# Adaptive-norm attention and expert kernel: PSUM banks of the head re-planned, norm affine folded into the projections

**Profile.** How to read it: one execution, slowest core, us unless ns; L and a number is a source line. 1 busy time by engine, 2 the same in 40 slices (tenths; PEclk the granted TensorE clock), 3 DMA queues, 4 the chain that set the end, 5 groups by cost and what they waited for, 6 DMA issues and landing times.

```text
span 306.4 us, 3710 instructions
## 1 busy us (share of the span) xinstructions
PE 274.7 (90%) x1156; PEld 216.0 (70%) x1156; DVE 213.2 (70%) x349; ACT 143.5 (47%) x221; POOL 143.1 (47%) x99
## 2 busy tenths in 40 slices
PE   3868547969889899999999999999999999999995
PEld 2636434857768667788888788787888888888883
DVE  2999897996588998899857767626455454455452
ACT  4524623523552446974354467544544444544420
POOL 1492475797144445474536234443444443344400
PEclk9967957996999999999999999999999999999999
DMA  7940001001035444445455354347454555445101
GB/s 239 393 176 1 0 0 51 2 0 51 4 103 143 142 112 158 150 116 182 154 171 171 91 168 114 87 134 238 146 144 147 166 171 164 141 138 198 60 1 70
DMA packets 18352, 37.51 MB, mean 122 GB/s; under 512 B 2944, under 2 KB 4736, under 8 KB 18208
## 3 DMA queue, kind: packets, MB, share of 16 engines
q1 hardware_dynamic: 17424, 35.95, 37.5%
q10 hardware_dynamic: 912, 1.38, 1.3%
HBM read 36.20 MB, written 1.11 MB: 122 GB/s over the span
## 4 chain that ended last, share of the span: by engine, by line
PE 59%; DVE 24%; issue 4%; POOL 4%; ACT 3%; DMA 3%; SPq 0%; DVEq 0%; POOLq 0%; ACTq 0%
PE bank L386 19%; PE bank L395 19%; PE bank L387 19%; DVE xtok L785 3%; DVE run L859 2%; DVE stats L733 2%; DMA xtok<-in_x 2%; DVE run L810 1%; DVE xtok L772 1%; DVE act_l L983 1%; DMA cwide<-crows 1%; DVE bank L971 1%; DVE run L862 1%; PE bank L481 1%; DVE bank L976 1%
## 5 line engine op out<-in xcount | busy, mean ns | idle before, releaser
L280 POOL TENSOR_TENSOR wl<-stage,wh 128x768 fp32r<-128x768 f32 x50 | 95.4, 1909 | 117.9 <-ACT wh L587 117.9
L386 PE MATMUL bank<-hh,wh 128*128 128x512 f32 x200 | 80.2, 401 | 4.1 <-POOL wl L280 2.0
L387 PE MATMUL bank<-hh,wl 128*128 128x512 f32 x200 | 79.2, 396 | 0.0
L659 ACT ACTIVATE act_h<-bank 128x512 fp32r<-128x512 f32 x50 | 29.9, 598 | 84.3 <-DVE bank L976 77.6
L395 PE MATMUL bank<-hl,wh 128*128 128x512 f32 x200 | 62.9, 396 | 0.0
L971 DVE TENSOR_TENSOR bank<-bank,cwide 128x512 f32<-128x512 f32 x44 | 30.7, 697 | 36.8 <-PE bank L395 35.3
L983 DVE TENSOR_TENSOR act_l<-bank,act_h 128x512 fp32r<-128x512 f32 x50 | 34.2, 684 | 23.9 <-ACT act_h L659 23.8
L386 PEld LDWEIGHTS bank<-hh,wh 128*128 128x128 f32 x200 | 37.6, 188 | 14.8 <-POOL wl L280 3.3
L395 PEld LDWEIGHTS bank<-hl,wh 128*128 128x128 f32 x200 | 37.5, 188 | 9.0
L387 PEld LDWEIGHTS bank<-hh,wl 128*128 128x128 f32 x200 | 37.6, 188 | 8.3
L587 ACT ACTIVATE wh<-stage 128x768 fp32r<-128x768 f32 x50 | 41.9, 841 | 0.0
(11 more groups left out here) (118 smaller groups left out, 315.2 us busy)
## 6 DMA issues: line engine op xcount, KB each, us to landing
stage<-in_tiles SPq DMA_DIRECT2D x50, 384.0 KB, 3.4
cwide<-crows SPq DMA_DIRECT2D x40, 128.0 KB, 3.5
cwide<-crows SPq DMA_DIRECT2D x8, 224.0 KB, 3.4
cwide<-crows SPq DMA_DIRECT2D x8, 192.0 KB, 3.6
qkv<-in_aw SPq DMA_DIRECT2D x5, 256.0 KB, 5.8
cwide<-crows SPq DMA_DIRECT2D x8, 160.0 KB, 3.4
xT<-in_xT SPq DMA_DIRECT2D x1, 1024.0 KB, 11.0
outT<-xT ACTq DMA_DIRECT2D x4, 256.0 KB, 2.9
```

The costliest lines, as they stand in the source:

```text
L280: pool.tensor_tensor(wl[:, r % RING, :], stage[:, r % STAGE, 0:WCOLS], wh[:, r % RING, 0:WCOLS], ALU.subtract).then_inc(wl_ready, 1)
L386: pe.matmul(out, wts_h[k], x_h[k], start=first and k == 0, stop=False)
L387: pe.matmul(out, wts_l[k], x_h[k], start=False, stop=False)
L659: act.activation(act_h[:, r % 3, :], u_ps[r % len(u_ps)][:], ACT.Copy).then_inc(acth_ready, 1)
```

**Timings so far.**

- median of 3 runs: 307.99 us (307.47 to 308.22)
- the profiled execution: 308.18 us, span 306.4 us
- TensorE (PE) matmul busy: 274.7 us, 90% of the span
- DVE busy: 213.2 us, 70%
- ScalarE (ACT) busy: 143.5 us, 47%
- GpSimd (POOL) busy: 143.1 us, 47%
- chain that ended last: PE 59%, DVE 24%, issue 4%, POOL 4%, ACT 3%, DMA 3%

**Computes.**

```python
mod = (silu(c) @ wmod).reshape(2, 6, 1, 256)
sa, ca, ga, sb, cb, gb = (mod[:, i] for i in range(6))     # ga, gb: kept at least 0.25 from zero
h = layernorm(x) * (1 + ca) + sa

# attention: layernorm again, then pooled by cumulative sums along the tokens
h = (h - mean(h)) * rsqrt(var(h) + 1e-5) * ln_g + ln_b
q, k, v = h @ Wq.T + bq, h @ Wk.T + bk, h @ Wv.T + bv
qw = exp((q @ Wqa.T + bqa) / 16);   qw = qw / cumsum(qw, axis=1)
mixed_keys = cumsum(qw * q, axis=1) * k
kw = exp((mixed_keys @ Wka.T + bka) / 16);   kw = kw / cumsum(kw, axis=1)
x = x + ga * (cumsum(kw * mixed_keys, axis=1) * v)

# experts: 16 routed (6 of them weigh in for each token) and a shared one
h = layernorm(x) * (1 + cb) + sb
combine = top6(softmax(h @ gate_w.T)), made to sum to 1
y = sum over e of combine[:, e] * ((silu(h @ g_e.T) * (h @ u_e.T)) @ w2_e.T) + shared expert
x = x + gb * y
```

**Patch.**

- Every group of the head gets a PSUM bank by name (HEAD_BANK) in place of a ring of six, and the groups k0, k1, x0, x1 of batch 0 are never copied out (STAYS): DVE reads them, and v0 and v1, in their banks. The modulation's row products are read in their banks too, and the first norm of batch 0 writes into banks 2 and 3. A cumulative sum takes an idle PSUM bank as its second, unused operand.
- The second norm's scale ln_g goes into the rows of Wq, Wk and Wv (ScalarE, two copies: rounded and full), and its shift ln_b goes through the same weights into the biases (12 one-column matmuls, turned_bias). The z groups come out of PSUM without an affine.
- ScalarE normalizes half of the tiles of batch 0's second norm and all four of batch 1's.
- In batch 0's pooling DVE no longer splits the reciprocal in halves, and GpSimd no longer multiplies by keys or values or adds to x; DVE does these. The third norm of batch 0 is taken in two parts of two tiles, straight from PSUM.
- The order of groups changes: qa0 and qa1 come ahead of k0 and k1, the last modulation comes right behind k1, and batch 1's k groups come ahead of ka0.
- LEAD goes from 2 to 3: the weights of a step are split three steps ahead.

```diff
-LEAD = 2
+LEAD = 3
...
+NORMED = (PROJ["q"], PROJ["k"], PROJ["v"])
...
-HEAD = [(0, n) for n in ("z0", "z1", "q0", "q1", "k0", "qa0", "qa1", "k1")]
-HEAD += [(1, n) for n in ("z0", "z1")] + [(0, n) for n in ("v0", "v1", "ka0", "ka1")]
-HEAD += [(1, n) for n in ("k0", "k1", "q0", "q1", "v0", "v1")] + [(0, n) for n in ("x0", "x1")]
+HEAD = [(0, n) for n in ("z0", "z1", "q0", "q1", "qa0", "qa1", "k0", "k1")]
+HEAD += [(1, n) for n in ("z0", "z1", "k0", "k1")] + [(0, n) for n in ("ka0", "ka1", "v0", "v1")]
+HEAD += [(1, n) for n in ("v0", "v1", "q0", "q1")] + [(0, n) for n in ("x0", "x1")]
 HEAD += [(1, "qa0"), (1, "qa1"), (0, "n0"), (0, "n1"), (0, "router")]
+STAYS = [(0, n) for n in ("k0", "k1", "x0", "x1")]
+HEAD_BANK = {(0, "z"): 6, (0, "q"): 0, (0, "qa"): 6, (0, "k"): 2, (1, "z"): 4, (1, "k"): 4, (0, "ka"): 6, (0, "v"): 0,
+             (1, "v"): 4, (1, "q"): 4, (0, "x"): 2, (1, "qa"): 4, (0, "n"): 6, (0, "router"): 3}
...
             def key_product(b, m):
-                product(b, m, kprod, [(mk_split, KD * b + m + 1), (group_out, NTH[b, f"ka{m}"])], qkv[b][:, 1, m, :])
+                product(b, m, kprod, [(mk_split[m], b + 1), (group_out, OUT[b, f"ka{m}"])], qkv[b][:, 1, m, :])
             def proj_low(j):
                 pool.wait_ge(awh_ready, j + 1)
-                pool.tensor_tensor(awl[:, j].rearrange("p k c -> p (k c)"), aw[:, j, :],
+                full = scaled[j] if j in NORMED else aw[:, j, :]
+                pool.tensor_tensor(awl[:, j].rearrange("p k c -> p (k c)"), full,
                                    awh[:, j].rearrange("p k c -> p (k c)"), ALU.subtract).then_inc(awl_ready, 1)
             def split_q(b, m):
-                pool.wait_ge(group_out, NTH[b, f"q{m}"])
+                pool.wait_ge(group_out, OUT[b, f"q{m}"])
                 pool.tensor_tensor(mxl[:, m, :], qkv[b][:, 0, m, :], mxh[:, m, :], ALU.subtract).then_inc(q_split, 1)
-            def weigh(nth, x, m, c):
+            def split_mixed():
+                pool.wait_ge(mk_full, 1)
+                pool.tensor_tensor(mxl[:, 0, :], qkv[0][:, 1, 0, :], mxh[:, 0, :], ALU.subtract).then_inc(mk_split[0], 1)
...
-            inverse_std(0, 0)
-            inverse_std(1, 0)
...
                 proj_low(PROJ[name])
-            split_q(0, 0)
-            inverse_std(1, 1)
+            inverse_std(1, 2, of_batch[1])
             for m in range(KD):
                 query_product(0, m)
-            weigh(1, 0, 0, whole)
-            split_z(0)
-            weigh(2, 0, 1, HALF[0])
-            mix(1, 0, 0, whole).then_inc(mk_ready[0], 1)
-            mix(2, 0, 1, HALF[0]).then_inc(mk_ready[1], 1)
-            split_z(1)
-            for s in range(LEAD - 1):
-                weight_low(s, s)
+            for k in range(KD):
+                split_z(k)
+            for m in range(KD):
+                weigh(m + 1, 0, m)
+            weight_low(0, 0)
+            split_mixed()
+            weight_low(1, 1)
             for m in range(KD):
                 key_product(0, m)
-            weigh(3, 1, 0, whole)
-            weigh(4, 1, 1, HALF[0])
-            attend(3, 0, whole)
-            attend(4, 1, HALF[0])
...
+            weight_low(2, 2)
+            for c in HALF:
+                weigh(4, 1, 1, c)
             for m in range(KD):
...
+            def turned_bias():
+                pe.wait_ge(vec_in, 16)
+                for i, j in enumerate(NORMED):
+                    pe.wait_ge(aw_in[j], 16)
+                    for m in range(KD):
+                        o = BIAS_COL + i * KD + m
+                        for k in range(KD):
+                            ins = pe.matmul(row_ps[3][:, o:o + 1], aw[:, j, k * D + m * P:k * D + (m + 1) * P],
+                                            vec[:, VEC["ln_b"], k:k + 1], start=k == 0, stop=k == KD - 1)
+                ins.then_inc(turned_done, 1)
+            turned_bias()
+            released = {(1, "k0"): (group_out, OUT[1, "z0"]), (1, "k1"): (group_out, OUT[1, "z1"]),
+                        (0, "v0"): (mod_taken, 1), (0, "v1"): (group_out, OUT[0, "q1"]),
+                        (1, "v0"): (group_out, OUT[1, "k0"]), (1, "v1"): (group_out, OUT[1, "k1"]),
+                        (1, "q0"): (group_out, OUT[1, "v0"]), (1, "q1"): (group_out, OUT[1, "v1"]),
+                        (0, "x0"): (mk_full, 2), (1, "qa0"): (group_out, OUT[1, "q1"])}
...
             for g in HEAD[:-1]:
-                if g == (0, "q1"):
-                    pe.wait_ge(rows_ready, len(ROW_PRODUCTS))
-                if g == (0, "v0"):
-                    pe.wait_ge(inverted, 2)
                 group(*g)
-                if g == (1, "v1"):
-                    modulation(["sb", "cb", "gb"], wmod_in, y_ps[1])
+                if g == (0, "k1"):
+                    pe.wait_ge(group_out, OUT[0, "q0"])
+                    modulation(["sb", "cb", "gb"], wmod_in, bank[0])
...
-            def proj_high(j):
+            def proj_high(j, chunks=range(KD)):
                 act.wait_ge(aw_in[j], 16)
-                act.activation(awh[:, j].rearrange("p k c -> p (k c)"), aw[:, j, :], ACT.Copy).then_inc(awh_ready, 1)
+                if j in NORMED:
+                    act.wait_ge(vec_in, 16)
+                    for k in chunks:
+                        c = slice(k * D, (k + 1) * D)
+                        for out in (awh[:, j, k, :], scaled[j][:, c]):
+                            ins = act.activation(out, aw[:, j, c], ACT.Copy, scale=vec[:, VEC["ln_g"], k:k + 1])
+                else:
+                    ins = act.activation(awh[:, j].rearrange("p k c -> p (k c)"), aw[:, j, :], ACT.Copy)
+                if KD - 1 in chunks:
+                    ins.then_inc(awh_ready, 1)
+            def normalize(b, tiles):
+                act.wait_ge(shift_ready, b + 1)
+                for t in tiles:
+                    n = b * NT + t
+                    act.activation(tok(b, t), tok(b, t) if b else h_ps(t), ACT.Identity, scale=rstd[:, 1, n:n + 1],
+                                   bias=neg_mean[:, n:n + 1]).then_inc(z_also_ready, 1)
...
                         full, high = hf[:, m, :], (hh[b] if b else h2h)[:, m, :]
-                        affine = {"scale": vec[:, VEC["ln_g"], m:m + 1], "bias": vec[:, VEC["ln_b"], m:m + 1]}
+                        affine = {}
                     elif kind == "n":
                         act.wait_ge(h_split, KD * b) if b else act.wait_ge(h2_split, KD * B)
...
             def mixed_high(b, m):
-                act.wait_ge(mk_ready[m], b + 1 + m)
-                act.activation(mxh[:, m, :], qkv[b][:, 1, m, :], ACT.Copy).then_inc(mkh_ready, 1)
+                act.wait_ge(mk_ready[m], b + 1)
+                src = qkv[b][:, 1, m, :] if b else bank[HEAD_BANK[0, "k"] + m][:]
+                act.activation(mxh[:, m, :], src, ACT.Copy).then_inc(mkh_ready, 1)
+                if b == 0:
+                    if m:
+                        act.wait_ge(mk_split[m], 1)
+                    act.activation(qkv[0][:, 1, m, :], src, ACT.Copy).then_inc(mk_full, 1)
...
-                if g == (0, "qa0"):
-                    act.wait_ge(vecs_ready, 1)
+            add_one(2)
+            normalize(0, range(NT // 2, NT))
+            for k in range(KD):
+                out_of(0, f"z{k}")
+            proj_high(PROJ["qa"])
+            proj_high(PROJ["v"], [0])
+            act.wait_ge(biases_ready, 1)
+            out_of(0, "q0")
+            proj_high(PROJ["v"], [1])
+            out_of(0, "q1")
+            proj_high(PROJ["ka"])
+            act.wait_ge(vecs_ready, 1)
+            out_of(0, "qa0")
+            normalize(1, range(NT))
+            out_of(0, "qa1")
+            for k in range(KD):
+                out_of(1, f"z{k}")
+            for s in range(LEAD - 1):
+                weight_high(s, s)
+            for k in range(KD):
+                out_of(1, f"k{k}")
+            weight_high(LEAD - 1, LEAD - 1)
+            for m in range(KD):
+                mixed_high(0, m)
+            for g in HEAD[HEAD.index((0, "ka0")):]:
                 if g == (0, "n0"):
                     act.wait_ge(mod_ready, 1)
-                if g == (0, "v0"):
-                    for s in range(LEAD):
-                        weight_high(s, s)
-                    for m in range(KD):
-                        mixed_high(0, m)
-                out_of(*g)
+                if g not in STAYS:
+                    out_of(*g)
             route_exp(0)
...
             def center(b):
                 dve.wait_ge(var_ready[0], b + 1)
-                dve.wait_ge(rows_ready, 2 * b + 1)
+                dve.wait_ge(ca_ready, b + 1)
                 for t in range(NT):
                     mark(dve.scalar_tensor_tensor(out=tok(b, t), in0=tok(b, t), scalar=mean(0, b, t),
-                                                  in1=ca_rows[:, b, :], op0=ALU.subtract, op1=ALU.mult))
+                                                  in1=row_ps[2 * b][:, 0:D], op0=ALU.subtract, op1=ALU.mult))
             def ln1(b):
```

(181 more changed lines are left out.)

152 lines of the change are left out of this document (59 added, 93 removed).

**Forecast.** The prediction took the kernel behind the head to be bound by TensorE, its start set by DVE's chain. It summed 6.5 us from the head and perhaps 0.5 us in the steps to 301.0 us, 80% range 297.0 to 305.0.

**Outcome.** Faster: a run takes 0.92% less time than it did.

The changed kernel takes 304.92 us (304.54 to 305.86, 4 runs) against 307.94 us for the kernel before: a ratio of 0.9908, 95% interval 0.9881 to 0.9935. It is faster by 3.0 us, or 1%, where 7 us were forecast.

What follows compares the result with a forecast made beforehand.

Steps and rivals of the forecast that it cites:

- the longer lead: Expert steps: the weights split three steps ahead should gain perhaps 0.5 us.
- an earlier start of the expert steps moves the end by nearly as much: Behind the head: with TensorE busy 142.24 of the last 146 us, a shifted start shifts the end nearly equally.
- The head, forecast 6.5 us: Work ahead of the expert steps: its gains less what is given back should come to 6.5 us.
- DVE's chain through batch 0's attention sets the start of the steps: Head: this chain on DVE fixes when the expert steps start, and the change acts on it.
- The first projection q0 some 4 us earlier: First stretch of the head: fewer normalizing instructions on DVE and no z0 copy put q0 some 4 us earlier.
- The first cumulative sum near 27.5 us: DVE in the head: the first cumulative sum starts near 27.5 us instead of 34.84, a gain of 7 to 8 us.
- A give-back because GpSimd splits batch 1's z before it weighs: GpSimd in the head: both batch-1 z splits precede its first weighing, placed near 38.6 us, before 39.59.
- Key weights: Head: mixing on DVE from PSUM and one split on each engine bring the key weights about 6 us earlier.
- Second pooling 0.5 us shorter: Head: the second pooling keeps its length, with full reciprocals and multiplies moved to DVE, about minus 0.5 us.
- Batch 1's qa groups keep their length: TensorE at the head's end: qa groups and n transposes, 69.83 to 76.5 us, keep their length; earlier norm gains nothing more.
- The strongest way to slower: Head: batch-1 splits on GpSimd come 8 us later than placed, every weighing waits, about 309.5 us; slower has chance 0.06.

**Why the prediction was partly wrong: the head gave more than forecast, the longer lead took it back.**

**The main cause of the small gain is the lead of 3**, that is, that the weights of a step are rounded and split three steps ahead and not two. The re-planned head starts the expert steps 9.6 us earlier, and about 6 us of that are lost again behind step 10. With the lead put back to 2 and all else as changed, the kernel took 298.91 us and not 304.92, 10 us ahead of the kernel before from step 6 to the end. With the lead of 3 alone put into the kernel before, it took 316.02 us and not 307.86. The forecast had counted the longer lead as a gain of 0.5 us in the steps, without a working. That is the step that failed: the term measured as a loss of 6.0 us. What it left out is that the longer lead makes ScalarE wait at another place, and what stands behind that place on ScalarE and GpSimd. With it fell the step that an earlier start of the expert steps moves the end by nearly as much. That holds with the lead of 2 (10.0 us at the last step) and not with the lead of 3 (3.65 us).

**How the lead costs.** The ring has six buffers and the down product runs three steps behind. With a lead of 3 the rounding of a new tile has to wait for the down product that PE does right behind the current step's up products: 14 waits, 22.0 us between 90 and 195 us, where the kernel before has none. With a lead of 2 it needs the down product of the step before, which is done. ScalarE's idle time in that stretch is nearly the same (49.6 us before, 51.8 us after), so it isn't the waiting that costs. ScalarE and GpSimd keep their order, and what is behind the rounding comes late. The rows name three places:

- GpSimd's split starts at another moment and meets DVE's products of batch 1 in steps 11 and 13: it starts 1.25 and 0.65 us ahead of them, and they took 1.14 and 1.74 us where they took 0.63 and 0.68 before. By step 19 the changed kernel had lost 1.0 us.
- In step 18 the inverse deviation stands behind the late split on GpSimd, and DVE waits 4.07 us for it, before 1.70. TensorE, which waited for the normed tiles, then fell from its 2.4 to its 1.2 GHz level: the granted clock was 0.50 from 164 to 166 us and 1.00 from 120 to 160 us, and the matmul rows behind the wait show 0.63 us where those ahead of it show 0.40. By step 22 another 3.6 us were lost. With the inverse deviation put ahead of the split the wait and the fall of the clock went away, and the kernel took 302.11 us, 2.8 us less.
- In step 23 the router's exponential stands behind the blocked rounding on ScalarE, and DVE waits 2.39 us for it. With the lead of 2 this wait isn't there. The last 1.3 us were lost from here on. No run took this wait away by itself.

The kernel before with the lead of 3 shows both waits of DVE with the same lengths, 4.07 and 2.39 us, so they come with the lead and not with the re-planned head.

That the place of ScalarE's wait alone would cost this, with GpSimd's splits where they were, isn't shown. The run that moved the rounding to where it needn't wait took 311.96 us, since it moved GpSimd's splits right ahead of DVE's products and sums: seven of these grew by 10.8 us in all.

**The head, forecast 6.5 us, gave 9.0 to 10.0** (298.91 against 307.86 us in time with the lead of 2, 10.0 us in its trace). Point by point:

- That DVE's chain through batch 0's attention sets the start of the steps: borne out. The router's scores come 9.7 us earlier, and with the lead of 2 all of the head's gain reached the end.
- The first projection q0 some 4 us earlier: right, ScalarE takes it out at 20.61 us where it did at 24.91.
- The first cumulative sum near 27.5 us, 7 to 8 us earlier: it came at 29.48, 5.4 us earlier. DVE stood idle for 2.89 us for batch 1's inverse deviation, which on GpSimd stands behind the last weight split of the projections. The forecast had overlooked that order.
- A give-back because GpSimd splits batch 1's z before it weighs: wrong. The weighing came at 36.07 us, 2.5 us earlier than the 38.6 forecast, while DVE still had the second reciprocal to do, so it cost nothing. Key weights came 7.6 us earlier (52.72 to 45.16), not 6.
- Second pooling 0.5 us shorter: right, 15.55 to 14.90 us from its first scan to its last sum with x.
- Batch 1's qa groups keep their length, so that the earlier norm gains nothing: wrong. From their first start to the transposes behind them they took 4.0 us, before 5.2, as the clock rose within them (rows of 0.40 us behind rows of 0.63), and the norm in two parts had its tiles ready in time.
- An operand in PSUM for the scans had no term of its own. With the scans' unused operand alone put back into SBUF four scans grew by 3.5 us in all, and the kernel took 303.62 us and not 298.91. A scan started 0.03 us behind a GpSimd product took 2.31 us and not 1.22, and with the second operand in PSUM the same scans took 1.16 to 1.22 us beside the same work of GpSimd (the half one 0.68). The Trainium skill, page "SBUF — State Buffer", section "Who interferes with whom", has the rule: a DVE instruction with two SBUF inputs contends with a GpSimd instruction that reads SBUF over a pair of ports that is locked exclusively, and the order of issue decides who is blocked. The traces agree: the scan of 2.31 us ended at 44.56 us, which is GpSimd's end at 43.49 and about a lone scan's time.

The strongest way to slower, in which batch 1's late splits on GpSimd hold up every weighing, didn't come about. The 80% range, 297 to 305 us, held the 304.92 us by luck: by two errors of opposite sign, and by 0.1 us at its edge.

**What to carry to other kernels.**

When one part of a change should gain and another is "free", price the second by the queues: for each instruction that moves ahead, find what it must now wait for and what stands behind it on the same engine. A longer prefetch lead in a fixed ring brings the reuse wait nearer by as many steps, and here the lead of 2 was worth 6 us. DVE work with all operands in SBUF next to GpSimd work should be given a PSUM operand or be kept clear of it in time, and whoever re-orders either engine should look at both again.

**What the runs showed of the hardware that wasn't expected.**

- An operand that the operation ignores counts. The scans ignore their second operand (bypass), and yet with it in SBUF they waited for GpSimd, and with it in an idle PSUM bank they didn't (1.97 to 2.31 us against 1.16 to 1.22).
- Who starts first decides who pays. With the lead of 2, DVE's products of 0.69 us kept their length and GpSimd's weight split beside them grew from 1.85 to 2.21 us; with GpSimd 0.3 us ahead, the same DVE product took 2.06 us and the split 1.83.
- The one-column matmuls ahead of the first transposes (24 in the trace) took 2.73 or 2.74 us in three executions, 2.98 us in a fourth and 5.12 us in a fifth, the slowest one with a granted clock of 1.00 in its window. Where they took 5.12 us the first norm's transposes waited for them. What sets this is open.
